# Destinations and gates of a routed unit loaded straight into their final tile, as a later step of the load queue

**Trace summary.** How to read it: one execution, slowest core, us unless ns; L and a number is a source line. 1 busy time by engine, 2 the same in 40 slices (tenths; PEclk the granted TensorE clock), 3 DMA queues, 4 the chain that set the end, 5 groups by cost and what they waited for, 6 DMA issues and landing times.

```text
span 728.2 us, 14599 instructions
## 1 busy us (share of the span) xinstructions
PE 511.0 (70%) x3817; PEld 369.8 (51%) x3818; DVE 564.3 (77%) x1307; ACT 465.4 (64%) x937; POOL 362.5 (50%) x376
## 2 busy tenths in 40 slices
PE   1386615563459799999991578756577989999920
PEld 0132215563424347887881467745233468887820
DVE  4988767879587966999992477886689669998935
ACT  1279998995354448988881466745535469988920
POOL 5023103232677772776775121226777717777760
PEclk9999978877568999999997678979789899999975
DMA  8700000000111243444432320001112424444418
GB/s 283 193 0 0 1 0 1 0 1 5 33 49 44 71 115 58 96 95 97 88 85 92 118 58 1 1 11 35 44 44 64 114 52 94 94 95 91 91 57 333
DMA packets 95048, 51.07 MB, mean 70 GB/s; under 512 B 76026, under 2 KB 84180, under 8 KB 94996
## 3 DMA queue, kind: packets, MB, share of 16 engines
q1 hardware_dynamic: 85908, 31.67, 17.9%
q0 software_dynamic: 9088, 18.76, 8.3%
HBM read 16.27 MB, written 23.90 MB: 55 GB/s over the span
## 4 chain that ended last, share of the span: by engine, by line
PE 32%; DVE 21%; issue 13%; SPq 12%; ACT 10%; DMA 5%; POOL 5%; ACTq 0%; DVEq 0%; POOLq 0%
SPq L539 6%; PE PC L1044 4%; PE PC L1248 3%; SPq L536 3%; SPq L540 2%; PE PC L1200 2%; POOL routed_rows L678 2%; PE PC L1201 2%; PE PC L1202 2%; DMA big<-routed_rows 2%; DMA RR<-expert_results 2%; DVE BN L1268 2%; PE PA L1230 2%; PE PA L1023 2%; DVE big L1473 1%
## 5 line engine op out<-in xcount | busy, mean ns | idle before, releaser
L734 POOL DMA_INDIRECT expert_results<-RR,DG x156 | 159.3, 1021 | 84.2 <-issue 49.3
L678 POOL DMA_INDIRECT routed_rows<-big,SLQ x128 | 137.6, 1075 | 56.0 <-issue 45.3
L1248 PE MATMUL PC<-W,big 128*128 x624 | 115.7, 273 | 6.2 <-DVE RR L1838 4.2
L969 ACT ACTIVATE SC<-PA,B1T,scl 128x256 f32<-128x256 f32 x208 | 100.7, 572 | 20.6 <-PE PA L1232 18.2
L1827 DVE SCALAR_TENSOR_TENSOR big<-SC,scl,big 128x1024 f16<-128x1024 f32 x78 | 100.2, 1285 | 2.8
L1250 PE MATMUL PC<-W,big 128*128 x468 | 85.7, 219 | 0.0
L1044 PE MATMUL PC<-QW,big 128*128 128x128 f32 x256 | 42.4, 343 | 42.8 <-DVE big L1473 28.0
L625 POOL TENSOR_TENSOR RS<-VA,halfneg 128x4 f32<-128x4 f32 x24 | 28.0, 1168 | 85.3 <-DVE VA L1507 85.2
L1824 DVE TENSOR_SCALAR big<-SC,scl 128x1024 f16<-128x1024 f32 x78 | 62.9, 806 | 5.7 <-ACT SC L969 5.7
L1248 PEld LDWEIGHTS PC<-W,big 128*128 128x128 f16 x624 | 57.6, 98 | 18.7 <-issue 14.5
L1044 PEld LDWEIGHTS PC<-QW,big 128*128 128x128 f32 x256 | 40.9, 255 | 44.9 <-DVE big L1473 29.4
(11 more groups left out here) (279 smaller groups left out, 1321.8 us busy)
## 6 DMA issues: line engine op xcount, KB each, us to landing
RR<-expert_results SPq DMA_DIRECT2D x16, 512.0 KB, 4.5
routed_rows<-pad_zeros SPq DMA_DIRECT2D x23, 128.0 KB
expert_results<-RR,DG POOLq DMA_INDIRECT x156
X<-n_L_attn_a_hidden_states SPq DMA_DIRECT2D x2, 1024.0 KB, 6.6
big<-in_L_ffn_w SPq DMA_DIRECT2D x1, 2048.0 KB, 8.9
routed_rows<-big,SLQ POOLq DMA_INDIRECT x128, 2.4
out_x<-X SPq DMA_DIRECT2D x8, 256.0 KB, 5.4
big<-routed_rows SPq DMA_TRANSPOSE x78
```

Of the source, the lines that this page charges most:

```text
L678: pool.indirect_dma_start(routed, bass.IndirectOffsetOnAxis(ap=SLQ[:, slot, t, c:c + 1], axis=0), XHL[:, slot, t, c, :].bitcast(I32), None ...
L734: pool.indirect_dma_start(results, bass.IndirectOffsetOnAxis(ap=DG[:, k, r, 0:1], axis=0), YT[:, k, r, :], None).then_inc(result_stored[k] ...
L969: ins = act.activation(HF[:, k % 3, b * RU:(b + 1) * RU], up_out(k, b), ACT.Gelu, scale=INV1, bias=B1T[:, bass.ds(b1_at + b, 1)])
L1248: last = pe.matmul(both, hh, W2[:, :, at], start=(b == 0), stop=(b == HB - 1))
```

**Timings so far.**

| what | value |
| --- | --- |
| time, median of 3 runs | 724.73 us (723.23 to 726.32) |
| the profiled execution | 730.35 us, of which the span is 728.2 us |
| busy share: PE, DVE, ACT, POOL | 70%, 77%, 64%, 50% |
| chain that ended last: PE, DVE, issue, SPq, ACT | 32%, 21%, 13%, 12%, 10% |
| DVE busy from 285 to 310 us | 24.68 of 25 us |
| DVE busy from 335 to 360 us | 22.46 of 25 us |

**Reference program.**

```python
def _L0_ffn_ref(x, gate_w, gate_b, w1, b1, w2, b2, ws1, bs1, ws2, bs2):
    E, K, HID = (8, 2, 512)
    xf = x.reshape(-1, DIM)
    logits = xf @ gate_w + gate_b
    top_w, top_i = jax.lax.top_k(logits, K)
    gw = jax.nn.softmax(top_w, axis=-1).astype(xf.dtype)
    combine = (gw[:, :, None] * jax.nn.one_hot(top_i, E, dtype=xf.dtype)).sum(axis=1)
    out = jnp.zeros_like(xf)
    for e in range(E):
        h = jax.nn.gelu(xf @ w1[e] + b1[e], approximate=False)
        out = out + combine[:, e:e + 1] * (h @ w2[e] + b2[e])
    shared = jax.nn.gelu(xf @ ws1 + bs1, approximate=False) @ ws2 + bs2
    return (out + shared).reshape(orig_shape)
```

**Modification.** The copy of the tails from `TAIL` to `DG` on VectorE, and its semaphore `dst_ready`, go. SyncE loads a unit's tail into `DG` itself, six steps after the unit's transposing load, once the results that used the same ring slot are stored. It reads the unit's row number into a register again for that. The consumers wait for the load.

```diff
                 def load_rows(u, h, k):
 
                     wait(sp, s["rh_ready"], layer * UNITS + u - RING + 1)
-                    wait(sp, s["dst_ready"], layer * UNITS + u - RING + 1)
                     row = sp.value_load(URI[0:1, bass.ds(u, 1)], min_val=0,
                                         max_val=E * REGION + (SPARE - 1) * RU)
                     unit = routed[bass.ds(row, RU), :].bitcast(F16)
                     sp.dma_start_transpose(XT2[:, k, :, :], unit[:, 0:2 * P]).then_inc(xt_turned[k], 16)
-                    sp.dma_start(TAIL[:, k, :, :].bitcast(I32),
+
+                    if isinstance(u, int) and u == RING - 1:
+                        all_rows_stored()
+
+                def load_tail(u, h, k):
+                    wait(sp, result_stored[k], 16 * RS_TILES * (turns(layer, k) + h))
+                    row = sp.value_load(URI[0:1, bass.ds(u, 1)], min_val=0,
+                                        max_val=E * REGION + (SPARE - 1) * RU)
+                    sp.dma_start(DG[:, k, :, :].bitcast(I32),
                                  routed[bass.ds(row, RU), P:ROW // 2].rearrange(
                                      "(r p) n -> p r n", p=P)).then_inc(tail_loaded[k], 16)
 
-                    if isinstance(u, int) and u == RING - 1:
-                        all_rows_stored()
-
-                steps(sp, UNITS, RING, [(0, load_rows)])
+                steps(sp, UNITS, RING, [(0, load_rows), (RING, load_tail)])
...
-                    act.wait_ge(s["dst_ready"], m + 1)
+                    act.wait_ge(tail_loaded[k], 16 * (turns(layer, k) + h + 1))
...
-                def routed_dest(u, h, k):
-                    dve.wait_ge(tail_loaded[k], 16 * (turns(layer, k) + h + 1))
-                    wait(dve, result_stored[k], 16 * RS_TILES * (turns(layer, k) + h))
-                    dve.tensor_copy(DG[:, k, :, :].rearrange("p r n -> p (r n)"),
-                                    TAIL[:, k, :, :].bitcast(U32).rearrange("p r n -> p (r n)")).then_inc(
-                                        s["dst_ready"], 1)
...
-                    dve.wait_ge(s["dst_ready"], m + 1)
+                    dve.wait_ge(tail_loaded[k], 16 * (turns(layer, k) + h + 1))
...
-                steps(dve, UNITS, RING, [(4, routed_out), (1, routed_dest), (1, routed_split)])
+                steps(dve, UNITS, RING, [(4, routed_out), (1, routed_split)])
```

More of the change, by code:

```diff
@@ L305, in build @@
         XT2 = carve([RING * RU]).bitcast(F16).rearrange("p (u c t) -> p u c t", u=RING, c=2)
-        TAIL = carve([RING * RS_TILES * (ROW - 2 * P) // 2]).bitcast(F16).rearrange("p (u r n) -> p u r n", u=RING,
-                                                                                   r=RS_TILES)
         YT = RR[:].rearrange("p k n -> p (k n)")[:, 0:RING * RU].rearrange("p (u r d) -> p u r d", u=RING, r=RS_TILES)
@@ L428, in build @@
             tail_loaded0 tail_loaded1 tail_loaded2 tail_loaded3 tail_loaded4 tail_loaded5
-            rh_ready gelu_done rhh_ready rhl_ready ro_ready low_made dst_ready out_done
+            rh_ready gelu_done rhh_ready rhl_ready ro_ready low_made out_done
             result_stored0 result_stored1 result_stored2 result_stored3 result_stored4 result_stored5
```

**After the run.** Slower: a run takes 5.2% more time than it did.

| what | before | after |
| --- | --- | --- |
| time, median | 726.12 us (722.83 to 728.71, 10 runs) | 763.37 us (758.36 to 769.56, 10 runs) |
| ratio, 95% interval | | 1.0518 [1.0483, 1.0554] |
| span of the profiled execution | 728.2 us | 755.5 us |
| busy share of VectorE | 77% | 74% |
| SyncE's queue (SPq) in the chain that ended last | 12% | 22% |

The kernel became slower by 37 us. The kernel before was run more often than for its first median, hence 726.12 us here and 726.77 us, from 13 runs, beside the experiments.

What follows compares the result with a forecast made beforehand. The prediction took SyncE's queue to bound the routed stage: 22.4 us more per layer, less 3.7 us and 1.7 us, made 17 us, twice that 34 us, hence 759 us, with a range of 742 to 774 us.

Steps and rivals of the forecast that it cites:

- the chain of waits runs through SyncE's queue, not through VectorE: Routed stage: SyncE's queue takes 2.79 us from one transpose to the next, already more than VectorE's 2.69 us.
- the second register load costs 0.7 us a unit: SyncE's queue, routed stage: loading the row number a second time for each tail was taken to add 0.7 us.
- 32 steps with 0.7 us more, less 3.7 us for six tails that no longer stand ahead, less 1.7 us, make the last transposing load of a layer 17 us later: SyncE's queue, per layer: 22.4 us more, less 3.7 us, leaves 18.7 us; less 1.7 us, 17 us.
- the 1.7 us: Per layer, estimated deduction for SyncE's lost wait on the copy and for what of VectorE's lead still hides.
- the tail arrives late but in time: Tail load, issued behind the transposing load six units ahead: wanted only once its unit's second product is done.
- The 3.7 us that the prediction took off: SyncE's queue, per layer: 6 x 0.61 us saved, as 32 tails instead of 38 precede the last transposing load.
- the wait for stored results is long satisfied: SyncE's queue, before the tail load: the wait for stored results should be long satisfied; no time was counted for it.
- the copy on VectorE is worth 0.07 us a unit, perhaps 0.15 us: VectorE, routed stage: removing the 0.41 us copy saves 0.07 us, perhaps 0.15 us with the split; nothing while SyncE is late.

**Why the prediction was right, and where four of its terms were off.**

The prediction was 759 us, in a range of 742 to 774 us; 763.37 us was measured. Its main step held. Of the terms added up on it some were too large and one was left out, and they nearly cancelled.

**The main cause of the measured outcome: SyncE reads the row number a second time for each unit, and its queue already set the length of the routed stage.** Put alone into the kernel before, with the copy and everything else kept, that second read took the kernel from about 727 to 758.05 us. Taken alone out of the kernel after, by keeping the number in a register, it brought the kernel to 725.25 us, 1.0011 [0.9971, 1.0052] of the time before. On the queue it lengthens the step from one transposing load to the next from 2.79 to 3.31 us, and to 3.30 us where it was the only change. VectorE, which looked like the limit, only waits longer: it was busy 24.68 of 25 us early in the stage before, and 20.59 of 25 us after.

The table gives the two parts of the routed stage, first layer / second layer, in us. First to last load is from the layer's first transposing load to its last; the rest is from there to the start of VectorE's last output.

| kernel | first to last load | last load to last output |
| --- | --- | --- |
| before | 111.2 / 111.7 | 14.1 / 13.2 |
| after | 123.3 / 124.7 | 18.5 / 18.3 |
| before, with the second register load alone added | 128.4 / 127.7 | 13.5 / 13.2 |
| after, with the tail three steps behind instead of six | 123.9 / 126.0 | 13.9 / 13.0 |
| after, with the number kept in a register | 106.8 / 105.8 | 18.3 / 18.4 |

**Step: the chain of waits runs through SyncE's queue, not through VectorE.** Right. The share of the queue in the chain went from 12% to 22%. In the kernel before, SyncE worked through the routed loads without a wait in the first layer and with one, 1.2 us, in the second. VectorE could use up the units loaded ahead: in the first layer it began a unit every 2.68 us from 291 to 331 us, and every 2.87 us from there to 375 us.

**Step: the second register load costs 0.7 us a unit.** Too large as a term of the sum. The gap between the transposing load and the tail's issue did grow by 0.66 us, from 0.18 to 0.84 us. But the whole step grew by 0.52 us, as the tail's issue and the way to the next transposing load became 0.04 and 0.09 us shorter. With the second register load as the only change the gap grew by 0.56 us and the step by 0.51 us.

**Step: 32 steps with 0.7 us more, less 3.7 us for six tails that no longer stand ahead, less 1.7 us, make the last transposing load of a layer 17 us later.** Too large; it came 12.1 and 13.0 us later, counted from the layer's first. Over the last 32 steps of the first layer the queue took (374.59 - 280.37) / 32 = 2.94 us a unit before and (382.76 - 275.19) / 32 = 3.36 us after, 0.42 us more and not 0.7; in the second layer it was 2.99 and 3.41 us. That is 13.4 and 13.7 us for the 32 steps, not 22.4. In the first layer most of the way from 0.52 to 0.42 us is that some transposing loads were issued slowly in the kernel before: its last 31 issues took 41.3 us in all, and 38.3 us after. Why they were slow was not tested. The six tails saved only 1.3 and 0.6 us, not 3.7: SyncE came to the seventh load sooner and then waited 2.0 and 3.6 us for TensorE's first product, which frees the first slot of the ring. The wait for the copy, which the 1.7 us were in part for, was the one of 1.2 us in the second layer.

**Step: the tail arrives late but in time.** Wrong. In the trace after, ScalarE waits for tails 19 times, 15.5 us in all. As a unit's tail is issued behind the transposing load of the unit six ahead, the compute engines run further behind the loads: when the last transposing load of a layer is issued, 16 outputs of VectorE, those of 8 units, are still to come in the kernel after, and 12, those of 6 units, in the kernel before. From that load to the last output it is 18.5 and 18.3 us instead of 14.1 and 13.2 us, 4.4 and 5.1 us a layer that the prediction did not count. With the tail three steps behind it is 12 outputs and 13.9 and 13.0 us again, and the kernel took 754.7 us, 9 us less than the change as it was made.

This part belongs to the place of the tail, at both paces of the queue. With the number kept in a register it is 16 outputs and 18.3 and 18.4 us too, but that kernel has its last transposing load 4.4 and 5.9 us sooner than the kernel before, and ScalarE waits 3.5 us for tails; so the one gives back what the other saves, and the time is that of before. Tails that no longer stand ahead of the last transposing load still have to be issued behind it. The 3.7 us that the prediction took off for them was no gain even where the load did come sooner.

Added up, 13.4 - 1.3 + 4.4 = 16.5 us and 13.7 - 0.6 + 5.1 = 18.2 us, where the prediction had 17 us a layer. The main cause was foreseen; that the total came so near was in part luck.

**Step: the wait for stored results is long satisfied.** The runs bear it out. The kernel with the number kept in a register has the same wait in the same place and is as fast as the kernel before, and in the trace after SyncE waits for a stored result once, 1.6 us, behind the last transposing load of the second layer.

**Step: the copy on VectorE is worth 0.07 us a unit, perhaps 0.15 us.** Still too much. In the kernel without copy and without second register load a unit took VectorE 2.64 us, where with the copy it took 2.68 us on the mean of 10 units and 2.69 us at most in the rows read for the prediction: 0.03 to 0.05 us, for a copy whose own row says 0.41 us. The split behind it takes 0.88 us without the copy and took 0.83 to 0.87 us with it, so the copy did not lengthen it. And that gain did not show in the time: 725.25 us against 726.77 us, with an interval that contains no change. The queue, at 2.71 us a unit where the chain runs through it, is even then slower than VectorE.

The page "DMA: Bandwidth & Descriptors" of the Trainium skill says, in its section "Issuing engines are not separate DMA queues", that starting DMAs from several engines saves only the time that a sequencer needs to initiate them, and that this is usually small beside the DMA itself. This case is one where it is not small: the transposing load's issue took 1.22 us, and where the chain of the kernel before once waits for such a load, at 335.22 us, it is 3.07 us from the start of the issue until it has landed. With the tail and the register load one unit took SyncE's queue 2.79 us, where it took VectorE 2.68 us, and the change added to exactly that time.

**What to carry to other kernels.**

Before work is moved to a queue that issues loads, add up that queue's own time per unit, register loads and address operations included, and compare it with the period of the busiest engine: a tiny load that looks free may stand in the longest loop of the kernel. What removing an operation saves is at most its distance from its own start to that of the operation behind it in a saturated stretch (0.07 us here, of which 0.03 to 0.05 us came), not the duration in its row. A load that is moved behind others in an in-order queue holds its consumers back by as many steps: put it no later than its ring demands, and count what then comes behind the last big load. A value that is wanted again some steps on is better kept in a register than loaded again: that alone took this kernel from 763.37 to 725.25 us.

**What the runs showed of the hardware.**

The register load itself, TENSOR_LOAD in the trace, takes 0.28 us in its row (median of 78), but with the register operations around it a second one made the queue's step 0.51 to 0.52 us longer, and the gap in which it stands 0.56 to 0.66 us. The Trainium skill, page "DMA: Bandwidth & Descriptors", section "Latency and other measured facts", gives `tensor_load` a floor of about 600 ns; the row in this trace, 0.28 us, lies below that, and the gap lies near it.

A VectorE copy of 128x4 elements with a row of 0.41 us moved the saturated engine's period by only 0.03 to 0.05 us. Its row overlaps the operation behind it, which starts 0.07 us after it.

The same split on VectorE took 0.74 us when it followed a wait of the engine; in the saturated stretch it took 0.83 to 0.87 us with the copy ahead of it and 0.88 us without. Why was not tested.
